# Rotated latent queries in three full tiles per four heads, decay exponentials signalled singly, and weight products dealt anew

## What was changed

Sublayer 10: the 96 rows of each half of four heads are laid one after the other over three tiles of 128 rows, so that a batch has 12 tiles in place of 16 heads. Each tile's rotated rows belong to two heads and are multiplied by `QR` in two products of 96 and 32, 64 and 64, or 32 and 96 rows. ScalarE spreads the folded weights into this order in sublayer 0, and `QR` is loaded in six pieces. Sublayer 3: each exponential is signalled by itself, VectorE waits for them one by one, and ScalarE takes the transposed input before the exponentials. Sublayer 0: other chunks stand at other points, and the store for 7 and the load for 10 move from a1 to c1.

```diff
+QUERY_TILES = ((0, 0, 96), (1, 0, 32), (1, 32, 96), (2, 0, 64), (3, 0, 96), (2, 64, 96))
...
+                body.take_xT(act, 0)
                 act.wait_ge(slope_ready.sem, 1)
                 for h in range(NH):
-                    last = nc.scalar.activation(decay[:, h, 0:S], pg.w(n, "dist"), ACT.Exp, scale=minus_slope[:, h:h + 1])
-                last.then_inc(exps_done.sem, 1)
+                    nc.scalar.activation(decay[:, h, 0:S], pg.w(n, "dist"), ACT.Exp, scale=minus_slope[:, h:h + 1])\
+                        .then_inc(exps_done.sem, 1)
...
-                dve.wait_ge(exps_done.sem, 1)
                 for h in range(NH):
+                    dve.wait_ge(exps_done.sem, h + 1)
                     last = nc.vector.scalar_tensor_tensor(out=decay[:, h, 0:S], in0=decay[:, h, 0:S], scalar=0.25,
...
+    def spread(self, bank, BIG, head):
+
+        source = bank[:, 0:KD * 2 * 96].rearrange("p (k t c) -> p k t c", k=KD, t=2)
+        for j, (h, first, last) in enumerate(QUERY_TILES):
+            if h == head:
+                at = sum(b - a for _, a, b in QUERY_TILES[:j])
+                taken = self.nc.scalar.activation(BIG[:, :, :, at:at + last - first], source[:, :, :, first:last], ACT.Copy)
+        return taken
...
-        parts = {"a0": (7, range(0, 4)), "b0": (7, range(4, 8)), "c0": (7, range(8, 10)), "a1": (7, range(10, 14)),
-                 "c1": (10, range(0, 4)), "a2": (10, range(4, 8)), "b2": (10, range(8, 12)), "c2": (10, range(12, 16)),
-                 "a3": (10, range(16, 20)), "d3": (10, range(20, 24))}
+        parts = {"a0": (7, range(0, 2)), "b0": (7, range(2, 6)), "c0": (7, range(6, 10)), "c1": (7, range(10, 14)),
+                 "c2": (10, range(0, 8)), "d3": (10, range(8, 24))}
...
-                    if at == "a" and i == 1 and 7 in folds.layers:
+                    if at == "c" and i == 1 and 7 in folds.layers:
                         folds.store(act, 7)
                         if 10 in folds.layers:
                             folds.load(act, 10)
...
-                    if s < NH:
+                    if s < NT:
                         pe.wait_ge(products_ready.sem, products_ready.at(i, s + 1 - len(ring)))
                         for half in range(2):
                             for m in range(KD):
-                                last = nc.tensor.matmul(ring[s % 4][0:CQ, half * S:(half + 1) * S],
-                                                        BIG[:, s, m, half * CQ:(half + 1) * CQ], body.xT[:, m, :],
+                                last = nc.tensor.matmul(ring[s % 4][:, half * S:(half + 1) * S],
+                                                        BIG[:, s // 3, m, half, s % 3, :], body.xT[:, m, :],
...
-                    if s >= 3 and s % 2 == 1:
-                        first = s - 3
...
+                    if s >= 3:
+                        tile = s - 3
+                        fill = 1 + tile // 3
...
+                        if tile % 3 != 1:
+                            pe.wait_ge(rotated_ready.sem, rotated_ready.at(i, tile + (2 if tile % 3 == 0 else 1)))
...
                         for half in range(2):
-                            for h in (first, first + 1):
-                                last = nc.tensor.matmul(acc.bank(fill)[(h % 2) * DC:(h % 2 + 1) * DC, at:at + S], QR[:, h, half, :],
-                                                        rotated[:, h % 4, half, :], start=(half == 0), stop=(half == 1))
+                            for h, opens, closes, lo, hi in parts:
+                                done = nc.tensor.matmul(acc.bank(fill)[(h % 2) * DC:(h % 2 + 1) * DC, (h // 2) * S:(h // 2 + 1) * S],
+                                                        QR[lo:hi, tile, half, :], rotated[lo:hi, tile % 4, half, :],
+                                                        start=(opens and half == 0), stop=(closes and half == 1))
...
-                        nc.vector.tensor_tensor(rotated[:, h % 4, :, :], src, qcos, ALU.mult)
+                        nc.vector.tensor_tensor(rotated[:, h % 4, :, :], src, qcos[:, h % 3, :, :], ALU.mult)
```

More of the change, by code:

```diff
@@ L241, in layouts @@
     folds[10] = xattn_latent(*[w[f"L3_xattn_{n}"] for n in ("Wq", "w_kc_q", "w_kc_kv", "W_qr", "W_kr", "Wo")], True)
-    L[7], L[10] = [], [("qcos", qcos), ("qsin", qsin)]
+    in_tiles = lambda a: np.concatenate([a[first:last] for _, first, last in QUERY_TILES]).reshape(3, P, 2, S).transpose(1, 0, 2, 3)
+    L[7], L[10] = [], [("qcos", in_tiles(qcos)), ("qsin", in_tiles(qsin))]
     turned = lambda a: a.transpose(0, 2, 1)
@@ L269 @@
 SPARE_AT = {3: 1600}
-FOLDED = {7: {"Q": 2048, "OUT": 2048}, 10: {"BIG": 6144, "OUT": 2048, "QR": 2048, "qcos": 512, "qsin": 512}}
-LOADS = {n: {5: 2, 10: 3}.get(n, 1) for n in range(12)}
+FOLDED = {7: {"Q": 2048, "OUT": 2048}, 10: {"BIG": 6144, "OUT": 2048, "QR": 1536, "qcos": 1536, "qsin": 1536}}
+QUERY_TILES = ((0, 0, 96), (1, 0, 32), (1, 32, 96), (2, 0, 64), (3, 0, 96), (2, 64, 96))
+LOADS = {n: {5: 2, 10: 2 + len(QUERY_TILES)}.get(n, 1) for n in range(12)}
 FOLD_AT, FOLD_ROOM = (3200, 1536), (13312, 14336)
@@ L2899, in take_raw, with early @@
                     nc.scalar.activation(th[:, k, :, :], view, ACT.Tanh, scale=0.5).then_inc(acc.empty.sem, 1)
-                def early(i):
-                    body.take_xT(act, i)
+                def early(i, turned=True):
+                    if turned:
+                        body.take_xT(act, i)
                     for k in range(2):
@@ L2912, in head @@
                 def head(i):
-                    early(i)
+                    early(i, turned=False)
                     late(i)
@@ L3084, in turned @@
         QR, OUT = shaped(self.room[1][0:CQ, 12288:14336], (NH, 2, DC)), shaped(self.room[0][:, 11264:13312], (NH // 2, D))
-        BIG = shaped(self.room[0][:, 4096:10240], (NH, KD, 2 * CQ))
+        BIG = shaped(self.room[0][:, 4096:10240], (NH // 4, KD, 2, 4 * CQ))
         self.turned_result = (self.room[0][:, 4096:10240], self.room[0][:, 11264:13312], self.room[1][0:CQ, 12288:14336])
@@ L3094, in turned @@
         return self.shared(m, QR, OUT) \
-            + [(lambda bank, h=h: big_fold(h, bank), flat(BIG[:, h, :, :]), P, KD * 2 * CQ) for h in range(NH)]
+            + [(lambda bank, h=h: big_fold(h, bank), BIG[:, h // 4], h % 4, KD * 2 * CQ) for h in range(NH)]
+    def spread(self, bank, BIG, head):
[5 more added lines that the diff above has]
+        return taken
     def tensor(self, pe, m, part):
@@ L3118, in scalar @@
                 act.wait_ge(self.stored[7], 16)
-            self.nc.scalar.activation(dst, self.banks[k % self.RING][0:rows, 0:size], ACT.Copy).then_inc(self.taken.sem, 1)
+            bank = self.banks[k % self.RING]
+            if m == 10 and c >= 8:
+                self.spread(bank, dst, rows).then_inc(self.taken.sem, 1)
+            else:
+                self.nc.scalar.activation(dst, bank[0:rows, 0:size], ACT.Copy).then_inc(self.taken.sem, 1)
     def store(self, eng, m):
@@ L3443, in latent_attention @@
         if rotate_queries:
-            QR, BIG = pg.w(n, "QR", NH, 2, DC, rows=CQ), pg.w(n, "BIG", NH, KD, 2 * CQ)
-            qcos, qsin = pg.w(n, "qcos", 2, S, rows=CQ), pg.w(n, "qsin", 2, S, rows=CQ)
+            NT = 3 * NH // 4
+            QR, BIG = pg.w(n, "QR", NT, 2, DC), pg.w(n, "BIG", NH // 4, KD, 2, 3, P)
+            qcos, qsin = pg.w(n, "qcos", 3, 2, S), pg.w(n, "qsin", 3, 2, S)
         else:
@@ L3460, in latent_attention @@
         if rotate_queries:
[L3461 to L3465, removed]
+            big_full = sig("big_full", NT)
+            products_ready = sig("products_ready", NT, len(ring))
+            rotated_ready = sig("rotated_ready", NT, 2)
+            rotated_used = sig("rotated_used", 2 * NT, 8)
+            rotated, crossed = sb("rotated", [4, 2, S]), sb("crossed", [2, 2, S])
         with nc.Block() as block:
@@ L3476, in rotate @@
                 def rotate(i):
-                    for h in range(NH):
+                    for h in range(NT):
                         pool.wait_ge(products_ready.sem, products_ready.at(i, h + 1))
@@ L3520, in rotated_queries @@
                         last.then_inc(big_full.sem, 1)
-                    if s >= 3 and s % 2 == 1:
-                        first = s - 3
-                        fill, at = 1 + first // 4, (first // 2 % 2) * S
-                        if first % 4 == 0:
+                    if s >= 3:
+                        tile = s - 3
+                        fill = 1 + tile // 3
+                        if tile % 3 == 0:
                             acc.wait_empty(pe, i, fill)
-                        pe.wait_ge(rotated_ready.sem, rotated_ready.at(i, first + 2))
+                        if tile % 3 != 1:
+                            pe.wait_ge(rotated_ready.sem, rotated_ready.at(i, tile + (2 if tile % 3 == 0 else 1)))
+                        at = 0
+                        parts = []
+                        for h, first, last in QUERY_TILES:
```

(29 more changed lines are left out.)

## The computation

```python
q_hk = (hidden_q @ Wq.T).reshape(Bv, Sv, H, K)             # H 16, K 128
q_big = jnp.einsum('bshk,hkq->bshq', q_hk, w_kc_q)         # q: 192 per head
q_big = _apply_rope(q_big, sin_q[None, :, None, :], cos_q[None, :, None, :])   # halves of 96
...
q_r = jnp.einsum('bshq,hqr->bhsr', q_big, W_qr)
k_r = jnp.einsum('bld,hdr->bhlr', kv_r, W_kr)
scores = jnp.einsum('bhsr,bhlr->bhsl', q_r, k_r)
attn = jax.nn.softmax(scores, axis=-1)
```

## Baseline

| quantity | before |
|---|---|
| median of 3 runs | 2054.46 us (2050.4 to 2055.29) |
| the profiled execution, its time | 2050.31 us |
| its span in the profile | 2048.4 us |
| PE busy | 1601.3 us (78%) |
| DVE busy | 1019.6 us (50%) |
| ACT busy | 495.2 us (24%) |
| POOL busy | 538.3 us (26%) |
| mean granted TensorE clock | 0.843 of full speed |

### One profiled run, no edit

How to read it: one execution, slowest core, us unless ns; L and a number is a source line. 1 busy time by engine, 2 the same in 40 slices (tenths; PEclk the granted TensorE clock), 3 DMA queues, 4 the chain that set the end, 5 groups by cost and what they waited for, 6 DMA issues and landing times. The chain is left out here.

```text
span 2048.4 us, 24636 instructions
## 1 busy us (share of the span) xinstructions
PE 1601.3 (78%) x8584; PEld 1082.2 (53%) x8584; DVE 1019.6 (50%) x2519; ACT 495.2 (24%) x1038; POOL 538.3 (26%) x442
## 2 busy tenths in 40 slices
PE   4865478986887589699987859999588789888474
PEld 3644245654654356456655646655356456655353
DVE  4779573454447423356652436723147454545234
ACT  1111031312103122145542324420133210111021
POOL 4556134210002301111101221000363044334332
PEclk8667698996878689899998988999858699988687
DMA  6151503310014200200002000000200200000232
GB/s 257 21 205 44 221 1 127 102 64 16 0 47 204 73 29 24 72 3 1 1 1 97 0 16 1 2 1 0 108 0 2 87 16 1 0 0 0 86 106 90
DMA packets 42314, 108.94 MB, mean 53 GB/s; under 512 B 20369, under 2 KB 31969, under 8 KB 39585
## 3 DMA queue, kind: packets, MB, share of 16 engines
q1 hardware_dynamic: 34672, 71.80, 9.7%
q0 software_dynamic: 6704, 20.29, 2.9%
q10 hardware_dynamic: 832, 15.47, 1.8%
HBM read 78.09 MB, written 29.46 MB: 53 GB/s over the span
## 5 line engine op out<-in xcount | busy, mean ns | idle before, releaser
L899 PE MATMUL bank<-weights 32*128 32x512 f32 (+2 forms) x512 | 158.1, 610 | 11.1 <-DVE s_nmax L983 8.5
L964 ACT ACTIVATE weights<-bank 128x512 f32<-128x512 f32 (+2 forms) x256 | 122.0, 523 | 178.9 <-DVE bank L996 95.6
L912 PE MATMUL bank<-s_qm,weights 32*128 32x256 f32 (+2 forms) x1024 | 149.4, 389 | 8.1 <-ACT weights L964 7.9
L453 PE MATMUL bank<-weights,s_oT 128*128 128x256 f32 x384 | 101.9, 424 | 34.9 <-ACT s_oT L3804 15.7
L103 POOL TENSOR_TENSOR s_norm_root_t<-s_norm_root_t,const 128x2 f32<-128x2 f32 x36 | 27.2, 755 | 372.9 <-DVE s_norm_root_t L389 372.9
L669 POOL TENSOR_TENSOR s_probs<-s_probs,s_sums 128x512 f32<-128x512 f32 x64 | 66.5, 1050 | 209.7 <-DVE s_sums L688 209.7
L3517 PE MATMUL bank<-s_xT,weights 128*96 128x256 f32 x512 | 119.0, 387 | 0.7 <-ACT s_xT L444 0.7
L912 PEld LDWEIGHTS bank<-s_qm,weights 32*128 32x128 f32 x1024 | 106.2, 203 | 19.1 <-ACT weights L964 12.6
L980 DVE TENSOR_REDUCE s_nmax<-bank 128x2 f32<-128x512 f32 x128 | 82.5, 687 | 65.1 <-PE bank L899 64.0
L3479 POOL TENSOR_TENSOR s_rotated<-s_rotated,s_crossed 96x512 f32<-96x512 f32 x64 | 81.1, 1267 | 114.4 <-DVE s_crossed L3662 114.4
L453 PEld LDWEIGHTS bank<-weights,s_oT 128*128 128x128 f32 x384 | 78.9, 210 | 56.7 <-ACT s_oT L3804 17.9
(11 more groups left out here) (335 smaller groups left out, 3414.1 us busy)
## 6 DMA issues: line engine op xcount, KB each, us to landing
weights<-in_weights_dram SPq DMA_DIRECT2D x1, 8350.5 KB, 22.6
weights<-in_weights_dram SPq DMA_DIRECT2D x1, 7351.5 KB, 20.1
weights<-in_raw_dram SPq DMA_DIRECT2D x1, 6656.0 KB, 25.3
weights<-in_raw_dram ACTq DMA_DIRECT2D x1, 6144.0 KB, 22.2
weights<-s_slots SPq DMA_DIRECT2D x46, 129.0 KB, 3.2
s_slots<-s_zero POOLq DMA_DIRECT2D x2, 2944.0 KB, 16.9
weights<-in_weights_dram SPq DMA_DIRECT2D x1, 5046.5 KB, 15.7
weights<-in_weights_dram SPq DMA_DIRECT2D x1, 4819.0 KB, 15.2
```

Source lines behind the costliest of these rows:

```text
L453: last = self.nc.tensor.matmul(y[:, t, :], xT[:, k, t * P:(t + 1) * P], w[:, k, :], start=(k == 0), stop=(k == chunks - 1))
L899: self.nc.tensor.matmul(bank[:, 0:2 * keys], self.qT[r:r + 32, p, Q, qt * P:(qt + 1) * P], self.kblk[r:r + 32, p, Q, :, (qt + 1) * P - key ...
L912: last = self.nc.tensor.matmul(bank[:, at:at + hi - lo], self.kone[r:r + 32, p, Q, s, kt * P:(kt + 1) * P], self.qm[r:r + 32, z % 2, s, lo ...
L964: self.nc.scalar.activation(self.probs[:, u % self.RING, 0:width], self.st_banks[u % len(self.st_banks)][:, 0:width], ACT.Exp).then_inc(se ...
```

## Expected

Sublayer 10's rotation was taken as bound by TensorE, which hardly idles. Gains of 11 us there, 4 in sublayer 3 and 4 in sublayer 0 summed to 19 us, giving 2035 us, range 2022 to 2055 us.

## On the chip

New time over old: 1.0146, so slower.

| quantity | before | after |
|---|---|---|
| median | 2054.72 us (4 runs, 2050.4 to 2055.29) | 2080.44 us (4 runs, 2074.41 to 2093.35) |
| ratio after/before | | 1.0146, 95% interval 1.0121 to 1.0171 |
| the profiled execution, its time | 2050.31 us | 2074.41 us |
| its span | 2048.4 us | 2072.6 us |
| mean granted TensorE clock | 0.843 | 0.848 |

A forecast was written before the change was run, and what follows sets the result against it.

The forecast's parts named there:

- if the two products of a tile, in different columns of the array as before, still overlap: Sublayer 10: condition under which 12 narrow groups in place of 8 add only 4.1 us per batch.
- strongest way to the other side: Sublayer 10: unequal narrow products don't overlap, doubling 12 groups of 1.02 us in four batches; 49 us more, 2084 us.
- the sum: Whole kernel: 11 us from sublayer 10, 4 from sublayer 3, 4 from sublayer 0; 19 us less, 2035 us.
- A wide product does cost its 256 columns and not its output rows: Sublayer 10 rotation: a tile costs what a head did, 1.81 us; four fewer give 7.2 us less per batch.
- where 3 were predicted: Sublayer 10 rotation: net gain of 3 us per batch, 12 us in four, taken as 11.
- the wait of 1.76 us for GpSimd at its end: Sublayer 10, end of a batch's rotation: the wait shrinks a little, behind three narrow groups in place of one.
- first query 4 us forward: Sublayer 3: scaling beside the exponentials and projections brings the first query from 484.62 to about 480.4; 4 us less.
- predicted 4 us shorter: Sublayer 0: net gain of 4 us after the moved products, the held read-back and the late chunks.
- the 7 us forecast: Sublayer 0: four products of 13.89 us move to where TensorE waits anyway; about 7 us less.
- the collision of the read-back with the raw load: Sublayer 0: the later load can hold up the read-back issued at 140.27; alone, 10 us more would give 2049 us.
- should have gained 11: Sublayer 10: 3 us less per batch, 12 us in four batches, taken as 11 us.

## Afterwards

### Why the prediction was wrong

The change packs four heads of 96 rows into three tiles of 128 in sublayer 10, signals the decay exponentials one by one in sublayer 3, and deals the weight products of sublayer 0 anew. 2035 us was predicted and 2080.44 us measured, against 2054.72 us before.

**The main cause.** In sublayer 10 two of three tiles are shared by a head with 96 rows and a head with 32, and by their times TensorE doesn't overlap the narrow products of such a pair. (The trace holds two records for each product of the code; a tile's narrow group is eight records.) Where two heads' narrow products have equal row counts, a group of eight takes 1.01 us; where they have 96 and 32, it takes 2.30 us. There are 8 such groups in each of 4 batches, so this costs 32 x 1.29 = 41 us. With nothing changed but the row counts (all narrow products over 128 rows, so that the sums mix two heads) the kernel took 2031.42 us, 0.9909 of the kernel before, and every group took 1.01 us. With 32 rows twice (starting at rows 0 and 96), 64 twice and 96 twice, each at 1.01 us, it took 2024.63 us in a single run. So it is neither the number of groups nor the starting row.

**The step that failed** is the condition "if the two products of a tile, in different columns of the array as before, still overlap". The trace of the kernel before shows overlap for 96 rows beside 96 rows and nothing for unequal ones; different columns aren't enough. The prediction named this as its strongest way to the other side, with 2084 us, and held it for unlikely. It doubled 12 groups of 1.02 us, 49 us in all; the runs show 8 groups of 2.30 us and 4 unchanged, 41 us. That its 2084 us lies so near the measured 2080.44 us is in part luck: this term was 8 us too large, and sublayer 0 came out 10.6 us longer than the sum had it, so the two partly cancel. Putting both halves of one head together took the unequal groups to 2.01 us. If every change of the row count inside a group costs the same, that splits the price into 0.145 us for each of the three changes and 0.86 us for the lost overlap; this split is an estimate. The Trainium skill, page TensorEngine Tiling (Array Packing), section Tiling Modes, says that changing the tiling mode, and not only the tile, drains the engine, and lists modes of 128, 64 and 32 rows. The runs agree in that 96 beside 96 and 32 beside 32 take 1.01 us and 96 beside 32 takes 2.30 us, if 96 rows and 32 rows fall into different modes; that the price is such a drain wasn't shown, and no run set 96 rows beside 128 or 64.

**What held in sublayer 10.** A wide product does cost its 256 columns and not its output rows, as forecast: thirty-two take 7.07 us with 96 output rows and with 128. With equal row counts the rotation of the second batch took 35.5 us (1694.77 to 1730.28 us) against 39.67 us before, 4.2 us less where 3 were predicted; the wait of 1.76 us for GpSimd at its end, forecast to shrink a little, was gone. As it was written it took 45.74 us, and 39.67 - 4.2 + 8 x 1.29 = 45.8. The stage as a whole was 23.3 us shorter with all products over 128 rows than before, 17.9 us of it in the four rotations and the rest in unchanged attention at a higher granted clock (the third batch's 26.3 us at 0.87 against 29.1 us at 0.79). As written it was 27.5 us longer.

**Sublayer 3** was predicted to bring the first query 4 us forward, to 11.2 us after the stage's head. With this edit alone it came 10.9 us after the head, the first scores came 4.03 us sooner, and the kernel took 0.9975 of the time before (0.9960 to 0.9990; medians of 2049.34 and 2053.27 us). That term was right. The stage's length moved by more (13.8 us in the changed kernel, 7.6 us with the edit alone), and sublayer 6, unedited, got 6.2 to 6.3 us longer in the same kernels, with a granted clock of 0.68 in its first 36 us where it had been 0.86.

**Sublayer 0** was predicted 4 us shorter and was 6.6 us longer. The gain of dealing the products anew was there and larger than the 7 us forecast: with the raw load issued only after the read-back (the whole kernel then took 2069.61 us, 1.0097 of the time before), the stage ended at 221.65 us, 11.6 us sooner than before. What was mis-sized is the collision of the read-back with the raw load, put at about 3 us together with the late chunks: it cost 18.2 us (239.86 against 221.65 us). In the changed kernel the read-back of 256 KB, in 256 packets of 1 KB, was issued at 126.84 us between the two parts of the raw load, and its data were used at 152.03 us, when the first part of 6 MB had landed (148.7 us) and the second of 2 MB was nearly down (153.9 us). The packets of the load's queue hold 18.6 KB on average. With the load behind it, the read-back took 6.8 us. The Trainium skill, page DMA: Bandwidth & Descriptors, section Queues, rings and completion order, says that a DMA engine goes round the queues by whole packets; by such turns a small packet can wait for a large one again and again. The trace agrees in that the small transfer, from another engine's queue, ends only shortly before the last of the large ones; that turns alone make up the 25.2 us wasn't shown.

**The sum.** Of 19 us forecast, sublayer 3's edit gave its 4. Sublayer 10 lost 27.5 us where it should have gained 11, and sublayer 0 lost 6.6 us where it should have gained 4. With the tiles left out, the rest of the change took 1.0028 of the time before (1.0015 to 1.0042), against 1.0146 for the whole, so the tiles carry about 24 us of the 30 us that this ratio amounts to (25.7 us by the medians). Whether the other two parts are a gain without the tiles, once the read-back is ahead of the load, wasn't run.

What stays open is why the granted clock differs between kernels in stages that no edit touches. With the tiles left out, sublayer 10 ran its old code and was 3.2 us longer than before; its first batch's attention took 26.7 us at 0.81 against 24.1 us at 0.93. Sublayer 6 is 6 us longer in every kernel that has the edit of sublayer 3. Of the kernel before there is one profile, so the faster start of its sublayer 6 may be chance or may hang on when the stage is reached; neither was shown.

### What to carry to other kernels

When small products of TensorE are packed beside one another, give them equal row counts; 96 beside 96 and 32 beside 32 overlap, 96 beside 32 takes more than twice as long, and no count of instructions or columns in the diff shows it. Before a large transfer is moved to another point, look for the short transfers that something waits for within its whole length, and issue it behind them. Where a forecast rests on one condition, look for a row that shows just that condition, and not one like it.

### What the runs showed of the hardware

- Eight narrow products (256 columns, 64 output rows) of two heads take 1.01 us for pairs of 32, 64, 96 or 128 rows, and 2.30 us (the heads alternating) or 2.01 us (one head after the other) for 96 beside 32, at a granted clock of 1.00. For 64 beside 64 both orders were run and take 1.01 and 1.02 us.
- Products of 32 rows that start at rows 0 and 96, in different columns, take the same 1.01 us as products that start at one row.
- A read-back of 256 KB took 25.2 us beside a load of 8 MB and a store of 2 MB on another engine's queue, 6.8 us beside the store alone, and 2.6 to 2.7 us in the other batches.
- Sublayer 6 took 218.6 us in the one profile of the kernel before and 224.7 to 224.9 us in all seven others, which reached it between 17 us sooner and 1.5 us later, with the same instructions; where its first 36 us were read, the granted clock was 0.86 before and 0.68 in two others.
- Sublayer 3, with the same instructions in all seven changed kernels, took 124.5 to 124.6 us in three of them and 130.8 to 131.1 us in four. So a few us of one stage's length in one profile say little of an edit; the distance from the stage's head to the awaited instruction says more.
